# A gated cross-attention and expert kernel: the sums of the softmax probabilities move from GpSimd to TensorE

**Trace summary.** How to read it: one execution, slowest core, us unless ns; L and a number is a source line. 1 busy time by engine, 2 the same in 40 slices (tenths; PEclk the granted TensorE clock), 3 DMA queues, 4 the chain that set the end, 5 groups by cost and what they waited for, 6 DMA issues and landing times.

```text
span 2064.3 us, 35326 instructions
## 1 busy us (share of the span) xinstructions
PE 1819.4 (88%) x12354; PEld 1546.5 (75%) x12355; DVE 1031.8 (50%) x2157; ACT 862.9 (42%) x1485; POOL 1103.8 (53%) x787
## 2 busy tenths in 40 slices
PE   6899889889888988989889887299999999999990
PEld 5777777777777777777777775188998989888890
DVE  3455565565565665665665665423332333333424
ACT  3344444444444444434434434134443444444520
POOL 2344544544544544545545535356655576675873
PEclk9999999999999999999999998699999999999995
DMA  5211221221231221221221203335534455453545
GB/s 188 73 57 35 71 87 33 70 90 33 64 96 33 64 90 39 64 88 41 64 88 41 64 13 107 120 120 171 172 136 157 144 177 172 144 201 132 189 131 178
DMA packets 103413, 208.22 MB, mean 101 GB/s; under 512 B 11344, under 2 KB 62224, under 8 KB 102652
## 3 DMA queue, kind: packets, MB, share of 16 engines
q1 hardware_dynamic: 90364, 173.96, 26.1%
q0 software_dynamic: 10880, 28.34, 4.4%
q10 hardware_dynamic: 2048, 4.33, 0.6%
HBM read 149.03 MB, written 57.54 MB: 100 GB/s over the span
## 4 chain that ended last, share of the span: by engine, by line
PE 74%; DVE 16%; issue 5%; ACT 3%; DMA 1%; POOL 1%; DVEq 0%; POOLq 0%; ACTq 0%
PE ph L1347 16%; PE py L1360 5%; PE py L1359 5%; PE py L1361 5%; PE pa L363 4%; PE po L476 4%; PE pa L364 4%; PE pa L365 4%; DVE junk L812 4%; PE pt L496 3%; PE pm L436 3%; PE pa L355 3%; PE pt L413 2%; PE pa L356 2%; PE pa L357 2%
## 5 line engine op out<-in xcount | busy, mean ns | idle before, releaser
L1509 POOL TENSOR_TENSOR wl<-wraw,wh 128x1024 fp32r<-128x1024 f32 x172 | 409.1, 2398 | 172.6 <-ACT wh L1389 168.1
L812 DVE CUSTOM_DVE_ANT_0 junk<-pm,mrow 100x732 bf16<-100x732 f32 x256 | 235.0, 918 | 139.1 <-PE pm L436 131.7
L1444 DVE CAST hh<-ph 128x384 fp32r<-128x384 f32 x176 | 98.2, 558 | 407.6 <-ACT ph L1404 407.6
L1060 POOL TENSOR_TENSOR acc<-prob 122x800 f32<-122x800 f32 x64 | 121.9, 1905 | 288.2 <-ACT prob L670 288.2
L670 ACT ACTIVATE prob<-prob,mkey 122x400 f32<-122x400 f32 x384 | 220.0, 623 | 126.5 <-DVE prob L797 126.1
L797 DVE TENSOR_TENSOR prob<-psc,shift 122x400 f32<-122x400 f32 x256 | 139.3, 571 | 204.3 <-PE psc L466 116.8
L1347 PE MATMUL ph<-xh,wh 128*128 128x384 f32 (+1 forms) x704 | 224.6, 319 | 12.4 <-issue 12.4
L1347 PE MATMUL ph<-xh,wl 128*128 128x384 f32 (+1 forms) x704 | 224.3, 319 | 0.0
L436 PE MATMUL pm<-kh,qbh 128*100 128x366 f32 x512 | 142.7, 361 | 92.1 <-DVE mx L812 88.2
L1404 ACT ACTIVATE ph<-ph,b 128x384 f32<-128x384 f32 x176 | 97.6, 554 | 301.9 <-PE ph L1347 301.7
L1347 PE MATMUL ph<-xl,wh 128*128 128x384 f32 (+1 forms) x704 | 223.7, 318 | 0.0
(11 more groups left out here) (180 smaller groups left out, 4052.6 us busy)
## 6 DMA issues: line engine op xcount, KB each, us to landing
wraw<-in_W SPq DMA_DIRECT2D x176, 512.0 KB, 4.5
expert_slots<-zero SPq DMA_DIRECT2D x32, 1024.0 KB, 9.7
craw<-in_ctx SPq DMA_DIRECT2D x16, 732.0 KB, 5.5
craw<-in_ctx SPq DMA_DIRECT2D x16, 712.0 KB, 5.4
xr<-expert_slots SPq DMA_DIRECT2D x10, 768.0 KB
expert_slots<-y POOLq DMA_DIRECT2D x7, 768.0 KB, 4.0
xn<-in_x SPq DMA_DIRECT2D x16, 200.0 KB
x<-in_x SPq DMA_DIRECT2D x16, 200.0 KB
```

The lines of the kernel that those rows point to most:

```text
L812: dve.tensor_tensor_reduce(junk[:, :, :], pm[0:LQ, :, 0:HALF], mrow[mpar][:, :, :], 1.0, MASKED, ALU.add, ALU.max, mx[:, h:h + 1]).then_in ...
L1509: pool.tensor_tensor(wl[j % RING][:, :, :], wraw[(j // 2) % RAW][:, :, j % 2, :], f32(wh[j % RING][:, :, :]), ALU.subtract).then_inc(e_lo, 1)
```

**Old kernel.**

| what | value |
|---|---|
| median of three runs (lowest, highest) | 2068.15 us (2067.78, 2071.54) |
| the profiled execution: its own time, its span | 2065.9 us, 2064.3 us |
| busy over the span: PE, PEld, DVE, ACT, POOL | 88%, 75%, 50%, 42%, 53% |
| 88 to 1223 us of the span (1135 us): PE, DVE, POOL busy | 1024.4, 676.8, 573.7 us |
| granted PE clock in that stretch | 0.99 |
| the three POOL additions, mean of one in that stretch | 1907, 1893, 1038 ns |
| PE idle for `mx` of DVE (L812), 80 to 1310 us | 87.0 us in 80 waits |
| PE idle ahead of L486 for the last addition on POOL | 3.6 us, once |
| step from one score product (L464 to L466) to the next | 0.18 us |
| POOL's second addition (L1061) in one g = 3 | 838.14 to 840.02 us |
| DVE's L899 in that group | 838.44 to 840.04 us |
| L899, L885, L895 after attention's last group: shortest | 231, 166, 226 ns |

**Computes.**

```python
# 16 batches; x: 100 rows of 512; ctx: 722 rows of 512; 16 heads of 32
q, k, v = layernorm(x) @ Wq.T + bq, ctx @ Wk.T + bk, ctx @ Wv.T + bv     # split into heads
attn = softmax(q @ k.T / sqrt(32), axis=-1)                              # over the 722 keys
x = x + tanh(g_xattn) * ((attn @ v) @ Wo.T + bo)
x = x + tanh(g_ffn) * experts(layernorm(x))                              # top 2 of 8 experts
```

**Change tried.** POOL's additions and their buffer `acc` are gone. PE multiplies each of the six tiles of `prob` with ones, for each of four heads, and accumulates in PSUM: 24 products, directly behind the 24 that weigh the values, in the same columns of the array. The four products of `sum_probs` between the scores are gone. What waited for the additions or for the values having been read now waits for `pv_done`, which comes behind the new products.

```diff
@@ weigh_values, sum_probs (PE)
                                          vv[par][:, t, c * P + h * DK:c * P + (h + 1) * DK],
                                          prob[0:KT, t, h * LQ:(h + 1) * LQ], start=(t == 0), stop=(t == NT - 1),
                                          tile_position=(0, h * DK))
-                last.then_inc(pv_read, 1)
-
-            def sum_probs(G):
-
-                wait(pe, sum_step, N_SUM * (G + 1))
-                for h in range(GH):
-                    last = pe.matmul(po[h * DK:(h + 1) * DK, P:P + LQ], ones[0:KT, 0:DK],
-                                     acc[:, 0, h * LQ:(h + 1) * LQ], start=True, stop=True,
-                                     tile_position=(0, h * DK))
+                for t in range(NT):
+                    for h in range(GH):
+                        last = pe.matmul(po[h * DK:(h + 1) * DK, P:P + LQ], ones[0:KT, 0:DK],
+                                         prob[0:KT, t, h * LQ:(h + 1) * LQ], start=(t == 0), stop=(t == NT - 1),
+                                         tile_position=(0, h * DK))
                 last.then_inc(pv_done, 1)
@@ iteration (PE)
                     scores(G, g, par, (0, 1, 2, 3))
-                    if g or prev:
-                        sum_probs(G - 1)
                     project(0)
@@ after the last iteration (PE)
-            sum_probs(NG * B - 1)
@@ shifted (DVE)
-                    wait(dve, pv_read, G)
-                    wait(dve, sum_step, N_SUM * G - 1)
+                    wait(dve, pv_done, G)
@@ POOL
-            def sum_tiles(G):
-
-                pool.wait_ge(p_ready, NT * (G + 1))
-                wait(pool, pv_done, G)
-                s = Chain(pool, sum_step, N_SUM * G)
-                s.link(pool.tensor_tensor(acc[:, :, :], prob[0:KT, 0:2, :], prob[0:KT, 2:4, :], ALU.add))
-                s.link(pool.tensor_tensor(acc[:, :, :], acc[:, :, :], prob[0:KT, 4:6, :], ALU.add))
-                s.then(pool.tensor_tensor(acc[:, 0, :], acc[:, 0, :], acc[:, 1, :], ALU.add))
...
                         lay_queries(G + 1, 0, nxt=b + 1)
-                    sum_tiles(G)
```

More of the change, by code:

```diff
@@ L158, in attention_phase @@
         prob = sb("prob", [P, NT, NQ])
-        acc = sb("acc", [KT, 2, NQ])
         shift = sb("shift", [KT, NQ])
@@ L234, in attention_phase @@
         shift_ready, qb_hi, qb_ready = sem("shift_ready"), sem("qb_hi"), sem("qb_ready")
-        sum_step, pv_done, norm_step = sem("sum_step"), sem("pv_done"), sem("norm_step")
-        pv_read, gbo_ready, ln1_done, ln2_done = sem("pv_read"), sem("gbo_ready"), sem("ln1_done"), sem("ln2_done")
+        pv_done, norm_step = sem("pv_done"), sem("norm_step")
+        gbo_ready, ln1_done, ln2_done = sem("gbo_ready"), sem("ln1_done"), sem("ln2_done")
         t_ready = A["t_ready"]
@@ L244, in attention_phase @@
         NCONST = 14
-        N_LN1, N_LN2, N_POW, N_GATE, N_POS, N_NORM, N_QT, N_SUM = 2, 2, 4, 7, 9, 2, 1 + NG, 3
+        N_LN1, N_LN2, N_POW, N_GATE, N_POS, N_NORM, N_QT = 2, 2, 4, 7, 9, 2, 1 + NG
         def sync(sp):
```

**Predicted.** Attention was taken to run at TensorE's pace, with pauses waiting for VectorE's maxima. Terms 66 - 25 - 46 - 4 = -9 us gave 2059 us, 2038 to 2086 in 8 of 10 cases; faster by over 0.2% 0.58.

**After the run.** Faster: a run takes 1.5% less time than it did.

The changed kernel takes 2036.98 us (2035.78 to 2037.59), against 2067.97 us before, measured beside it: a ratio of 0.9848, 95% interval 0.9831 to 0.9865. That is 31 us less; 9 were forecast. The profiled execution took 2037.2 us, its span 2035.7.

What follows compares the result with a forecast made beforehand.

Steps and rivals of the forecast that it cites:

- Twenty-four more products cost 1.03 us per group, fully exposed: Behind each group's last maximum product, 24 added TensorE products at 0.043 us each, nothing hiding them: 66 us over 64 groups.
- The four old products with ones, between the scores, cost 0.40 us, so the net on TensorE is 41 us: Removing the block of four sums between the scores saves 0.40 us, 63 times, 25 us; 66 added leaves plus 41.
- Without the additions 3.1 us per batch come back, 46 us in all: VectorE's small operations no longer held up beside GpSimd's additions: 1.95 and 1.15 us back in two groups, over 15 batches.
- other VectorE work: In the group before the one followed, VectorE's other work was to leave about 1.15 of 1.4 us as gain.
- The wait of 3.6 us for the last sum, at the end of attention, gives 4 us more: At attention's end TensorE waits 3.6 us for the last sum; its removal was to save some 4 us.
- The strongest way to the other side: TensorE waits as long for another producer, or other GpSimd operations move in: about 2105 us; slower by over 0.2% given 0.26.
- The term of the stall: VectorE's small operations held up beside GpSimd's additions, with TensorE waiting for the maxima: 46 us to come back over 15 batches.
- that of the products: TensorE's products with ones in attention: 66 us added, 25 us removed, net plus 41 us.

**Why the direction was right and the size wrong.**

**The main cause.** The gain does not come from GpSimd's work being gone, nor from the way the sums are handed over, but from when GpSimd's additions ran: beside three small VectorE operations on expert slots, in the third and fourth group of each batch. VectorE's maxima stand behind these operations, and TensorE waits for the maxima. In the kernel before:

```profile
838.14 1.88 POOL L1061 TENSOR_TENSOR acc<-acc,prob 122x800 f32<-122x800 f32 x1
838.18 0.22 DVE L897 TENSOR_REDUCE idf<-skv 100x8 f32<-100x64 f32 x1
838.44 1.60 DVE L899 TENSOR_SCALAR gone<-rankv,cum 100x8 f32<-100x8 f32 x1
840.09 1.04 POOL L1062 TENSOR_TENSOR acc<-acc 122x400 f32<-122x400 f32 x1
```

VectorE's L899, 0.23 us of work, ends at 840.04, and the addition at 840.02: it stood still until GpSimd had finished. L897, which reads one tensor from SBUF, ran through in 0.22 us beside the same addition. With the additions of the old kernel merely started after these operations, and nothing else changed, the time was 2004.2 us: 64.6 us of standstill and of what hangs on it. The products that replace the additions make a group 0.51 us longer on average than in that kernel, 33 us over 64 groups. 64.6 less 33 leaves 32; measured were 31.

The Trainium skill, "SBUF — State Buffer", section "Who interferes with whom", states that a VectorE operation with two SBUF inputs contends with a GpSimd operation that reads SBUF, that `tensor_scalar` can contend in its 2-port modes, that `tensor_reduce` does not, and that the one that issues first keeps the shared ports for its whole length while the other blocks. The rows agree: 1499 and 1147 ns for the two `tensor_tensor`, 1612 for the `tensor_scalar`, 0.22 us for the reduction; in which mode the `tensor_scalar` ran, no row shows.

**Point by point.**

- *Twenty-four more products cost 1.03 us per group, fully exposed.* Right. Values and sums fill 2.20 us where the values alone took 1.16 (787.53 to 788.69 in the kernel before), 1.04 more. With 20 of the 24 taken out, attention's groups were 0.85 us shorter, 0.043 for each product, as forecast.
- *The four old products with ones, between the scores, cost 0.40 us, so the net on TensorE is 41 us.* The 0.40 is right as far as it was read, from the last score product to the start of the next projection (0.58 against 0.18). But that projection then took 0.33 us to the start of the next one instead of 0.23, so the block cost 0.50. The net is 1.03 less 0.50, about 0.53 us per group; measured were 0.45 to 0.54 against the old kernel with the additions moved, which makes 33 us, not 41.
- *Without the additions 3.1 us per batch come back, 46 us in all.* Here the forecast failed, by size: it was 4.4 us per batch, 61 us over batches 1 to 14 in the traces and 64.6 in the measured times. In the third group 1.42 us came back, where 1.15 had been put in for other VectorE work that was thought to stay in the way. In the fourth, 1.95 us had been read from one group, in which TensorE waits 2.61 us for its third maximum. That wait shrank to 0.38, by 2.23. And that group was of the cheaper kind. In 8 of 14 batches TensorE came out of the same wait with its clock halved, products every 0.43 us instead of 0.23, and the group took 19.3 us instead of 17.9. With the additions moved in that group alone it took 15.7 us in every batch, and the half-clock stretches were gone. So 2.2 us came back in some batches and 3.6 in the others, against the 1.95 taken for all.
- *The wait of 3.6 us for the last sum, at the end of attention, gives 4 us more.* Of no weight. The changed kernel's lead over the one before shrank in the last batch, which runs without projections, from 33.2 us at its start to 29.1 at its last broadcast: the products cost 4 us there. The end of attention behind it gave back 2.5.
- *The strongest way to the other side,* in which VectorE's stalls end but TensorE waits as long for another producer, did not happen: its waits for the maxima fell from 87 to 37 us and no other grew by as much.

The sum of large terms of both signs was sound in kind. The term of the stall was 15 to 19 us too small and that of the products 8 us too large, and both errors point the same way.

The change was also not the best way to remove the cause: with the additions kept on GpSimd but begun behind the slot operations the kernel took 2004 us, 33 us less than the changed one.

**What to carry to other kernels.**

An operation that lasts many times its own shortest duration may be waiting, though the profile counts it as busy, as the 1612 ns for 231 here: compare its mean with its minimum, and look at what ends when it ends. Before moving work off an engine that is off the critical path, ask whether it costs by its length or by its place; where it is the place, try first a wait that starts it some microseconds later; here that was worth 33 us more than a replacement on the engine that sets the time. When one instance is read to size a repeated effect, read the neighbouring periods too: here 8 of 14 were 1.4 us dearer.

**What the runs showed of the hardware that was not expected.**

A wait of 2.6 us on TensorE was followed by a half-clock stretch in 8 of 14 batches and by none in the others, with the same work around it (granted clock 0.57 from 919 to 923 us, full in the group read for the forecast). With idle additions put back into the changed kernel the same wait was 1.8 to 2.1 us, and a half-clock stretch followed in 2 of 14; what decides between them stays open. The Trainium skill, "TensorE: Matmul & The Clock Gate", section "HAM oscillation — how this bites in real kernels", tells of waits for DMA that bring the clock down again; here the wait was for VectorE.

GpSimd's addition of 122 x 800 f32 took 1.52 us where a buffer of zeros was added to itself, and 1.89 to 1.91 us where the two operands lay in different places; what makes the difference was not tried.
